# Expert weights loaded between routing tiles, ranking products at other row tiles, nested questions for further groups

**Profiler page.** The page is one execution under the profiler, slowest core; times in us unless marked ns, Lnnn a source line. Parts: engine busy times, 40 slices in busy tenths (PEclk is TensorE's granted clock), DMA queues, the critical chain, the costliest instruction groups (busy, mean ns, idle before and its releaser), DMA issues. The chain is left out here.

```text
span 2680.1 us, 35315 instructions
## 1 busy us (share of the span) xinstructions
PE 2063.6 (77%) x8703; PEld 1554.1 (58%) x8704; DVE 1498.4 (56%) x3029; ACT 591.7 (22%) x1505; POOL 1253.0 (47%) x1251
## 2 busy tenths in 40 slices
PE   6986677677676777777777765673999999999995
PEld 4664445444444544544444544553888888888884
DVE  8654677767777777777788864774212212122211
ACT  3542111111111111111111112332222222222221
POOL 5102565666665666777777751675211211212121
PEclk8987778787887787887888877775999999999998
DMA  8422443434443444444444434453222223232324
GB/s 269 165 92 82 113 120 98 112 111 114 122 116 106 114 118 117 124 122 128 121 122 126 128 91 157 153 176 122 52 51 64 60 43 68 35 68 36 68 35 117
DMA packets 159743, 283.78 MB, mean 106 GB/s; under 512 B 29162, under 2 KB 118228, under 8 KB 158868
## 3 DMA queue, kind: packets, MB, share of 16 engines
q0 software_dynamic: 71312, 179.36, 26.9%
q1 hardware_dynamic: 80012, 83.93, 10.0%
q10 hardware_dynamic: 8312, 19.39, 2.1%
HBM read 214.44 MB, written 74.53 MB: 108 GB/s over the span
## 5 line engine op out<-in xcount | busy, mean ns | idle before, releaser
L791 POOL DMA_INDIRECT hbuf<-table,recb x847 | 805.6, 951 | 332.3 <-issue 324.7
L848 PE MATMUL psum<-msg,ident 128*128 128x256 f32 x1840 | 546.9, 457 | 261.8 <-DVE msg L1007 261.8
L848 PEld LDWEIGHTS psum<-msg,ident 128*128 128x128 f32 x1840 | 423.2, 235 | 396.9 <-DVE msg L1007 297.0
L1407 POOL DMA_INDIRECT acc<-yo,id_now x104 | 161.4, 1552 | 639.6 <-DVE yo L1680 612.3
L1470 PE MATMUL psum<-f_xT,fw 128*128 128x256 f32 x1664 | 381.4, 388 | 31.8 <-issue 18.2
L1470 PEld LDWEIGHTS psum<-f_xT,fw 128*128 128x128 f32 x1664 | 323.4, 195 | 82.5 <-issue 21.3
L1480 PE MATMUL psum<-fw,hT 128*128 128x256 f32 x1664 | 367.8, 379 | 0.0
L996 DVE SCALAR_TENSOR_TENSOR prod<-psum,hd 128x1024 f32<-128x1024 f32 x230 | 281.5, 1224 | 147.3 <-PE psum L839 121.8
L1480 PEld LDWEIGHTS psum<-fw,hT 128*128 128x128 f32 x1664 | 312.5, 190 | 40.0
L1521 ACT ACTIVATE hT<-psum,fb 128x256 f32<-128x256 f32 x416 | 195.0, 473 | 600.9 <-PE psum L1470 539.3
L999 DVE TENSOR_REDUCE al<-prod 128x32 f32<-128x1024 f32 x230 | 280.7, 1220 | 7.9
(11 more groups left out here) (310 smaller groups left out, 2342.2 us busy)
## 6 DMA issues: line engine op xcount, KB each, us to landing
xr<-xs SPq DMA_DIRECT2D x53, 260.0 KB, 2.7
hbuf<-table,recb POOLq DMA_INDIRECT x847
fw<-in_w ACTq DMA_DIRECT2D x12, 1024.0 KB, 7.3
table<-tab SPq DMA_DIRECT2D x49, 136.0 KB, 1.7
recs<-rec ACTq DMA_DIRECT2D x3, 2216.0 KB, 8.5
xnd<-xn SPq DMA_DIRECT2D x49, 128.0 KB, 1.8
xrow<-xnd SPq DMA_DIRECT2D x49, 128.0 KB, 2.2
q2d<-qsq SPq DMA_DIRECT2D x49, 128.0 KB
```

The lines of the kernel that those rows point to most:

```text
L791: pool.indirect_dma_start(hbuf[:, b, s, :], None, table, bass.IndirectOffsetOnAxis(ap=rec_i[:, b, s, REC // 2 - 1:REC // 2], axis=0)).then ...
L848: mm = pe.matmul(AC[:, 0:C], ident[:], msg[:, k % 2, s, :], start=(k == 0 and s == 0), stop=False, skip_group_check=True)
L1407: pool.indirect_dma_start(acc, bass.IndirectOffsetOnAxis(ap=id_now[:, r:r + 1], axis=0), yo[:, r, :], None, compute_op=ALU.add).then_inc(s ...
```

**Old kernel.**

| | before |
|---|---|
| time, median of 3 (us) | 2681.99 (2678.57 to 2684.51) |
| profiled execution (us) | 2681.93, span 2680.1 |
| VectorE, share of the span | 56% |
| GpSimd, share of the span | 47% |
| TensorE, share of the span | 77% |

**Reference program.**

```python
xn = layernorm(x)
# edges: softmax over the edges of each target node, 8 heads of 32
alpha = leaky(h[src] @ a_src + h[dst] @ a_dst + sum(relu(edge_attr @ edge_W.T + edge_b) * h[dst]))
gnn = segment_sum(h[src] * softmax_by_dst(alpha)) + bias          # h = xn @ W.T
mix = (v + q2 @ kv / sqrt(N)) @ W_out + b_out                     # kv = sum over nodes of k2 (x) v
x = x + gnn + mix
# experts: the two best of eight by softmax(xt @ Wr + br), weights renormalised
xt = layernorm(x)
y_e = gelu((layernorm(xt) * g_e + b_e) @ W1[e] + b1[e]) @ W2[e] + b2[e]
out = x + sum(weights * y_of_the_two_experts)
```

**Change tried.** The weights of the first two experts are issued one transfer at a time, behind the loads of routing tiles 16, 22, 32 and 38, and `qrow` has six buffers in place of three. The products of the ranking stand behind row tiles 17, 20 and 31 to 37 in place of 21, 24 and 36 to 42, and some of ScalarE's casts and copies stand a tile earlier or later. On GpSimd, TensorE and VectorE the question for a further group is asked inside the one before, so that the first "no" skips all that follow.

```diff
@@ -37,7 +37,7 @@
 XCAP = -(-NP // FT) + 1
 FMAX = (2 * NP - X) // FT + X
 XW = C + 4
-QR, AR, RB = 3, 14, 7
+QR, AR, RB = 6, 14, 7
 BIG = 1e30
 LN_EPS = 1e-5
 MASK = -4e30
@@ -280,8 +280,8 @@
                 XT = [bank[0][:, 0:C], bank[3][:, 0:C]]
                 HP = [bank[1][:, 0:ROW], bank[2][:, 0:ROW]]
                 MP = [bank[6][:, 0:C], bank[7][:, 0:C]]
-                CASTS = {2: (0, 1), 4: (0, 2), 13: (1, 0), 15: (1, 1), 17: (1, 2), 25: (2, 0), 26: (2, 1), 27: (2, 2)}
-                REPEATS = {6: (0, 1), 8: (0, 2), 19: (1, 1), 21: (1, 2), 29: (2, 1), 31: (2, 2)}
+                CASTS = {2: (0, 1), 4: (0, 2), 13: (1, 0), 15: (1, 1), 17: (1, 2), 24: (2, 0), 26: (2, 1), 28: (2, 2)}
+                REPEATS = {6: (0, 1), 8: (0, 2), 19: (1, 1), 21: (1, 2), 30: (2, 1), 32: (2, 2)}
                 BEFORE, TOTAL = bank[4][:, 64:64 + DC], bank[4][:, 128:128 + DC]
 
                 with nc.Block() as block:
@@ -403,12 +403,12 @@
 
                         for t in range(NT + 1):
                             rows_step(t)
-                            if t == 21:
+                            if t == 17:
                                 following()
-                            if t == 24:
+                            if t == 20:
                                 counts()
-                            if 36 <= t < 36 + NT // NC:
-                                sorted_meta(t - 36)
+                            if 31 <= t < 31 + NT // NC:
+                                sorted_meta(t - 31)
 
                     @block.scalar
                     def _(act):
@@ -809,10 +809,14 @@
                                     gate(pool, rec_turned, 2 * t, passed)
                                     gate(pool, hd_used, t, passed)
                                 fetch_tile(t + 1, 1 - b)
-                            for k in range(2, GMAX):
+                            def further(k):
                                 with pool.If(n > k):
                                     for s in range(GS * k, GS * k + GS):
                                         gather(b, s)
+                                    if k + 1 < GMAX:
+                                        further(k + 1)
+
+                            further(2)
 
                         gate(pool, staged, 1, passed)
                         fetch_tile(0, 0)
@@ -889,14 +893,28 @@
                             after(pe, oo_ready, t)
                             for k in range(2):
                                 collect(b, k, before)
-                            for k in range(2, GMAX):
-                                if not is_last(t):
+
+                            def further(k):
+                                if is_last(t):
+                                    with pe.If(n > k):
+                                        collect(b, k, before)
+                                        if k + 1 < GMAX:
+                                            further(k + 1)
+                                else:
                                     with pe.If(nn > k):
                                         encode(1 - b, k, upto)
-                                if k == 2:
-                                    project(t)
-                                with pe.If(n > k):
-                                    collect(b, k, before)
+                                        with pe.If(n > k):
+                                            collect(b, k, before)
+                                        if k + 1 < GMAX:
+                                            further(k + 1)
+
+                            if not is_last(t):
+                                with pe.If(nn > 2):
+                                    encode(1 - b, 2, upto)
+                            project(t)
+                            with pe.If(n > 2):
+                                collect(b, 2, before)
+                            further(3)
                             if not is_at(t, 0):
                                 sums(t - 1, 1 - b, P)
 
@@ -1046,12 +1064,22 @@
                             ch.run(v.reciprocal(rl[:], rl[:]))
                             if not is_last(t):
                                 score(1 - b, 1, upto)
-                            for k in range(2, GMAX):
-                                with v.If(n > k):
-                                    weigh(b, k, before)
-                                if not is_last(t):
+
+                            def further(k):
+                                if is_last(t):
+                                    with v.If(n > k):
+                                        weigh(b, k, before)
+                                        if k + 1 < GMAX:
+                                            further(k + 1)
+                                else:
                                     with v.If(nn > k):
+                                        with v.If(n > k):
+                                            weigh(b, k, before)
                                         score(1 - b, k, upto)
+                                        if k + 1 < GMAX:
+                                            further(k + 1)
+
+                            further(2)
                             ch.end()
                             if is_last(t):
                                 finish(t, b, upto)
@@ -1317,6 +1345,7 @@
             HB = bank[1:5]
             NB = NT // RB
             LAG = 6
+            WEIGHTS = {16: (0, 0), 22: (0, 1), 32: (1, 0), 38: (1, 1)}
 
             def tiles_of(eng, e):
 
@@ -1338,12 +1367,18 @@
                     for dst, src in ((fb1[:], b1_in), (fb2[:].rearrange("p e c -> p (e c)"), b2_in), (lng[:], lng_in),
                                      (lnb[:], lnb_in)):
                         sp.dma_start(dst, src).then_inc(ld_b, 16)
-                    for e in range(2):
-                        sp.dma_start(fw1[:, e, :, :], w1[e].rearrange("(o p) f -> p o f", p=P)).then_inc(ld_w[e], 16)
-                        sp.dma_start(fw2[:, e, :, :], w2[e].rearrange("(m p) c -> p m c", p=P)).then_inc(ld_w[e], 16)
+
+                    def weights(e, half):
+                        if half == 0:
+                            sp.dma_start(fw1[:, e, :, :], w1[e].rearrange("(o p) f -> p o f", p=P)).then_inc(ld_w[e], 16)
+                        else:
+                            sp.dma_start(fw2[:, e, :, :], w2[e].rearrange("(m p) c -> p m c", p=P)).then_inc(ld_w[e], 16)
+
                     for t in range(NT):
                         if t + QR < NT:
                             load(t + QR)
+                        if t in WEIGHTS:
+                            weights(*WEIGHTS[t])
                         sp.wait_ge(x2_ready, t + 1)
                         sp.dma_start(acc[t * P:t * P + P, :], xm[:, t, :]).then_inc(st_x2, 16)
 
```

**Outcome.** Change in run time: -3.1%.

The changed kernel takes 2600.4 us (2593.8 to 2603.48, median of 8 runs) against 2681.96 us (2678.57 to 2689.07, 8 runs): a ratio of 0.9689, 95% interval 0.9674 to 0.9703, or 82 us less. The profiled execution of the changed kernel took 2590.44 us (span 2588.7), about 10 us under its median, so its trace shows 91 us less than the trace of before.

A forecast was written before the change was run, and what follows sets the result against it. The prediction took VectorE to run nearly through in the edge stage, TensorE to end the first stage last, and GpSimd's scatters to run gapless in routing. Gains of 40 + 13 + 13 = 66 us gave 2616 us, 8 in 10 between 2588 and 2652.

The forecast's parts named there:

- the edge term: Edge stage: skipping refused questions saves VectorE about 0.9 us a tile, 44 us in all, taken as 40 us.
- The price of a refusal, 0.13 us: Start of VectorE's edge tiles: each refused question costs about 0.13 us, from 2.56 us after 12 and 1.91 us after 7.
- GpSimd's room running out in some tiles: Edge stage: GpSimd, idle 88.0 us over 42 tiles, may lack room in some tiles, so 40 us instead of 44.
- TensorE, "which VectorE also waits for, drops its own refusals": Edge stage: VectorE also waits for TensorE, which sheds its own refused questions; no separate size given.
- The first stage, 13 us: First stage: with ranking products some 13 us earlier, attribute rests reach ScalarE in time and TensorE's waits go; 13 us gained.
- The lower clock: First stage: TensorE comes back at a lower clock after standing 5.55 and 4.25 us behind ScalarE; no price given.
- Routing, 13 us: Routing: GpSimd's 35.6 us wait for the first ranking shrinks about 15 us; weights colliding with row gathers may return 2.
- The way to end slower: Edge stage: leaving nested questions costs a long jump and instruction fetch, 1.5 us a tile net, 74 us: 2730 us; slower 0.04.

**Why the prediction was right, and where its terms were off.**

The main cause is that VectorE, which paces the edge stage, no longer runs through the refused questions for further groups (a refusal is a question answered with no). With the questions nested on VectorE alone the kernel took 2625.1 us in place of 2682.4; with them nested on TensorE alone 2680.4. The forecast was 2616 us as 40 for the edges, 13 for the first stage and 13 for routing; the time was 2600.4 us, within the range given, and the trace shows 60, 14.4 and 10.4 us. The mechanisms of the three terms held in the main, and only the edge term was off by much.

*The price of a refusal, 0.13 us, was too low.* This is the term that was mis-sized. It came from two starts of tiles in the trace before, 2.56 us of idle time after 12 refusals and 1.91 us after 7. Two things were wrong in that comparison. The starts belong to the second and the first tile of the loop's body, and these two differ by 0.45 us by themselves. And one of the 7 refusals comes before the last score of the next tile (the product that begins VectorE's work on a group), since that tile has one group more; only 6 stand in the 1.91 us. Compared at one place, the idle time before is 2.19, 1.83 and 1.46 us after 10, 8 and 6 refusals: 0.18 us each. VectorE met 416 refusals in its 48 tiles that have a successor; nested, 53 are left (one in most tiles, two where the successor has more groups), so 363 fall away, 66 us at 0.18 us. Measured: VectorE's idle time ahead of its first softmax operations, which open the tiles, fell from 107.6 to 39.6 us, by 68.0.

*GpSimd's room running out in some tiles* was forecast, and is a small part of what was seen. By tile size, from the starts of VectorE's tiles in both traces:

| groups in the tile and its successor | tiles | VectorE's idle time saved, us a tile | tile shorter by, us |
|---|---|---|---|
| 4 and 4 | 15 | 1.67 | 1.73 |
| 5 and 5 | 17 | 1.30 | 1.19 |
| 6 and 6 | 6 | 0.94 | 0.53 |

With 6 groups little over half of the saving arrives. GpSimd's gathers, one in about 1.25 us, then follow one another nearly without a gap: in the changed kernel, 8 of the 12 tiles with 22 or more of its transfers have no idle time beyond the usual 0.30 us between them. But VectorE's waits over the edge stage (engine, instruction, releaser: us in total, times, longest), before and then after, show that most of the time is given back elsewhere. L996 and L1014 are the scores, L1028 and L1046 the operation that takes the gathered rows:

```profile
DVE prod L996 <- PE psum L839: 121.8, 103, 4.3
DVE al L1028 <- DVE al L1025: 38.5, 45, 0.9
DVE prod L996 <- issue: 19.4, 38, 0.5
DVE al L1028 <- DMA hbuf<-table,recb: 11.5, 4, 5.3
...
DVE prod L1014 <- PE psum L843: 123.7, 95, 4.3
DVE al L1046 <- DVE al L1043: 36.1, 42, 0.9
DVE prod L1014 <- issue: 22.9, 44, 0.5
DVE al L1046 <- DMA hbuf<-table,recb: 16.4, 7, 5.4
```

Ahead of the scores the idle time rises by 5.4 us (141.2 to 146.6), ahead of the gathered rows by 2.5 us (50.0 to 52.5): together the 8 us that separate 68 from 60. Why the scores give back 5.4 us no run shows; TensorE's refusals are not the reason, for the edge stage takes as long with VectorE alone nested (1327.8 us) as with all three engines (1327.4).

*TensorE, "which VectorE also waits for, drops its own refusals"* was not a source of gain; this step of the edge term failed. Before the change VectorE's first score of the next tile showed 0.52 or 0.53 us of idle time, in part of the tiles put down to TensorE, and it looked as if both engines bound. It shows the same 0.53 us, and starts at the same 5.2 us after the tile's first softmax operation, when TensorE's transposes come 1.5 us earlier (TensorE alone nested) and when they come 1.3 us later (VectorE alone nested), so this idle time is not a wait for TensorE. With VectorE and TensorE both nested the kernel took 2623.5 us, no different from VectorE alone. VectorE does wait for TensorE there after the change, but in four of the first tiles only, 0.88 to 1.44 us.

*The first stage, 13 us,* was right in mechanism and size. Before, ScalarE waited 6.51 and 7.72 us for VectorE's attribute rests, which follow the ranking, and TensorE's row tiles stood 5.55 and 4.25 us behind ScalarE. With the first product 13.2 us earlier ScalarE waits 0.59 us once, TensorE at most 0.69 us, and the stage ends 14.4 us earlier; without the nesting it ended 15.4 us earlier. The lower clock, which the forecast named without a price, is a good part of it: from 90 us to the end of the stage TensorE's idle time fell by 8.4 us (17.1 to 8.7) and its busy time, for the same work, by 5.9 us (134.9 to 129.0), at a mean granted clock of 0.93 of full speed before and 0.99 after, nearly all of it the upper level. Before, the row tile right after each of the two long waits took 0.69 us; now those behind the short waits take 0.44 us. No run separates the products' new places from the shifted casts and copies of ScalarE.

*Routing, 13 us,* had the right gain and too small a price. TensorE waited 15.18 us for a query row behind the weights, and no longer does; GpSimd's first wait, for the ranking behind it, shrank by 14.6 us, as forecast (15). The weights gave back 4.3 us, not 2: the first two of the four transfers, issued at 1606.3 and 1631.9 us, meet the row gathers of the scatter's next tiles, and VectorE waits 4.43 and 6.28 us for them. After the other two it waits at most 1.94 us. In the kernel before, whose weights had landed by then, the longest such wait is 2.39 us; in the changed kernel without the nesting the first two transfers are again followed by waits of 5.04 and 4.82 us, the other two by at most 2.73. No run separates the later weights from the six query buffers. The chain of waits of the changed kernel, from 1600 to 1645 us (start, us, what), shows one gather that had nearly landed when the first transfer was issued, and the two that met a transfer:

```profile
1604.65 3.17 DMA arow<-aggs,place_i
...
1608.58 5.73 DMA arow<-aggs,place_i
...
1633.98 7.49 DMA arow<-aggs,place_i
```

Each of the two delays a ranking, and GpSimd stands 2.46 us each time. The Trainium skill, "DMA: Bandwidth & Descriptors", section "Issuing engines are not separate DMA queues", says that transfers started by ScalarE, SyncE or GpSimd run on the same 16 DMA engines and interleave. The trace agrees: a gather started by GpSimd took 5.73 and 7.49 us with SyncE's weights under way, beside 3.17 us.

*The way to end slower*, a long jump out of the nested questions costing 1.5 us a tile, did not occur: from the seventh tile to the last but one VectorE's idle time at a tile's start is 0.51 to 0.53 or 0.97 to 0.99 us whatever the number of groups left unasked, less than before everywhere but at the first and the last tile.

The three stages account for 85 us of the 91 us by which the profiled executions differ; 6.6 us lie in the expert stage, whose code is unchanged, and the median gain is 82 us.

**What to carry to other kernels.**

A refused question on the engine that paces a loop is paid almost in full (here 0.18 us, eight or nine times a tile; of 68 us saved on VectorE 60 came off the stage), and the same question cost nothing on TensorE, which had 1.3 us of room: nest, or otherwise skip, on the pacing engine first. To price a small cost from the trace, let the data vary it, compare only repetitions of the same position in the loop's body, and count only what lies inside the gap that is measured. Idle time put down to another engine is a wait only if it changes when that engine is earlier or later; the constant half microsecond here was none.

**What was not expected of the hardware.**

In VectorE's loop of two tiles the start of the body's first tile costs about 0.45 us more than that of the second (2.64 beside 2.19 us, 0.98 beside 0.51 us), whatever was asked before it. The loop's jump back lies just before that first tile; that the jump is the cost was not tested. And the price of refused questions is linear from 6 to 10 of them, 0.18 us each.
